# Cross-attention and mixture-of-experts block on eight cores: query normalisation of tiles 1 to 3 on ScalarE, and a new order of all statements

## The edit

Two things. **First**, `query_norm(t)` of tiles 1 to 3 goes from VectorE to ScalarE: instead of `(x - mean) * rstd` on VectorE, ScalarE computes `Identity(x * rstd + shift)` with `shift = -mean * rstd`, two instructions on a tile (6 in all), and VectorE computes the six columns of `shift` in one small new instruction, `query_shift`. Tile 0 stays as it was. **Second**, the lists of GpSimd, ScalarE, VectorE and TensorE are all put in another order. No other instruction is added, taken out or resized, the 46 constant matmuls included, though they stand elsewhere. In the compiled program there are now two `ACT_TABLE_LOAD`, since the first Gelu stands ahead of the first Tanh.

The diff, cut to its core: the new and the moved functions (`query_norm` and its counter, on ScalarE and on VectorE, and `query_shift`), then a piece of TensorE's list behind the gates of tile 0, then a piece of ScalarE's list at the first Gelu.

```diff
+        shift = sb("shift", [P, N])
...
-        s_xq = sem("s_xq")
+        s_xq = [sem("s_xq0"), sem("s_xq1")]
+        s_shift = sem("s_shift")
...
+            def query_norm(t):
+                act.wait_ge(s_shift, 1)
+                for c in range(C):
+                    n = C * t + c
+                    ins = a.activation(xq[:, n, :], xs[:, t, c, :], ACT.Identity, bias=shift[:, n:n + 1],
+                                       scale=rstd[:, n:n + 1])
+                ins.then_inc(s_xq[1], 1)
...
-                ins.then_inc(s_xq, 1)
+                ins.then_inc(s_xq[0], 1)
+
+            def query_shift():
+                n = slice(NB[0], N)
+                dve.wait_ge(s_xrstd[1], 1)
+                v.scalar_tensor_tensor(out=shift[:, n], in0=mv[:, n, 0], scalar=-1.0, in1=rstd[:, n],
+                                       op0=ALU.mult, op1=ALU.mult).then_inc(s_shift, 1)
...
             gates(0)
             warm_up(2)
             warm_up(2)
+            gates_t(0)
+            warm_up(1)
+            causal(0)
+            warm_up(1)
+            each(exp_powers)
             scores(0)
-            gates_t(0)
-            each(exp_powers)
...
             decay(2)
             decay(3)
-            square_turned(4, 1)
-            square_turned(4, 0)
-            route(0)
             gelu(0, 0, 0)
             gelu(0, 0, 1)
+            head_squares(1)
+            route(0)
             gelu(0, 1, 0)
             gelu(0, 1, 1)
```

More of the change, by code:

```diff
@@ L799, in _ @@
             softplus(0)
+            query_log()
+            query_rstd_later()
+            query_norm(1)
+            gate_rows_of(0)
+            exp_transposed(0)
+            exp_power(0)
+            query_norm(2)
+            decay(0)
+            query_norm(3)
+            least_normalizer(0)
+            exp_power(1)
             transposed(1)
+            transposed(2)
+            exp_transposed(1)
             query_heads(1, 0)
-            exp_power(0)
             query_heads(1, 1)
-            exp_transposed(0)
@@ L1417, in _ @@
+            head_sums(0)
+            safe_sums(0)
+            centred_heads(0)
+            series_term(0, 2)
+            exp_join(1, 0)
+            least_variance(0)
+            exp_join(1, 1)
+            series_term(0, 3)
+            square_sums(0)
+            head_variance(0)
             exp_join(1, 2)
-            tile_picks(1)
-            exp_join(1, 0)
+            exp_join(0, 1)
+            exp_join(0, 0)
+            head_scale(0)
             gate_bias(1)
-            negative_sums(0)
@@ L1914, in _ @@
+            exp_square_turn(1, 0)
+            exp_square_turn(1, 1)
+            exp_square(0, 2)
+            exp_square(2, 0)
+            exp_square(2, 1)
             exponents(1)
+            exp_square_turn(0, 2)
+            exp_square_turn(2, 0)
+            exp_square_turn(2, 1)
+            norm_t(0)
             least_normalizer(1)
-            exp_square(0, 2)
-            exp_square(1, 0)
-            exp_square_turn(1, 1)
+            exp_square(3, 1)
+            exp_square(3, 0)
@@ L1934, in _ @@
             scores(1)
-            exp_square_turn(3, 1)
-            exp_square_turn(3, 0)
-            exponents(3)
-            exp_square(2, 2)
             exp_square(4, 1)
             exp_square(4, 0)
-            scores(2)
+            causal(3)
+            exponents(3)
+            values(1)
+            exp_square(1, 2)
             hidden(0, 0, 0)
             hidden(0, 0, 1)
-            values(1)
+            scores(2)
             hidden(0, 1, 0)
@@ L2016, in _ @@
             hidden(2, 2, 1)
+            output(2, 1)
             sums_t(1)
[L2018 removed]
             hidden(2, 3, 0)
@@ L2023, in _ @@
             hidden(2, 4, 1)
-            norm_t(3)
             output(2, 3)
-            logits(3)
             hidden(2, 5, 0)
             hidden(2, 5, 1)
-            rotate(1)
+            norm_t(3)
+            output(2, 4)
+            weights_t(2)
             hidden(2, 6, 0)
             hidden(2, 6, 1)
-            output(2, 4)
+            logits(3)
+            hidden(2, 7, 0)
+            hidden(2, 7, 1)
             output(2, 5)
-            hidden(2, 7, 0)
-            weights_t(2)
-            hidden(2, 7, 1)
             output(2, 6)
```

537 lines of the change are left out of this document (254 added, 283 removed).

## The program it belongs to

```python
def block(x, ctx):
    q = layernorm(x)                                    # "normalised queries"
    ig, fg = gates(q, ctx)                              # (tokens, 4 heads) each
    cum = cumsum(log_sigmoid(fg))
    log_D = cum[:, None] - cum[None, :] + ig            # causal: -inf above the diagonal
    D = exp(log_D - max(log_D))
    C = q @ ctx.T / sqrt(32) * D                        # per head
    h = C / (max(|sum C|, exp(-max)) + 1e-6) @ ctx
    x = x + headnorm(h) * outnorm_weight
    xn = layernorm(layernorm(x)) * gamma + beta
    abel = gelu(xn @ abel_w + abel_b)
    w = softmax(top2(xn @ gate_w + gate_b))             # over 8 experts
    moe = sum_e w[e] * (gelu(xn @ ew1[e] + eb1[e]) @ ew2[e] + eb2[e])
    moe = moe @ expm(gens[0]) @ expm(gens[1]) @ expm(gens[2])
    g = sigmoid([abel, moe] @ gc_w + gc_b)
    return x + layernorm(x) + abel * (1 - g) + moe * g
```

## Where the time went without the edit

| what | us |
|---|---|
| median of 3 runs | 109.43 (108.59 to 109.59) |
| the profiled execution, its own time | 109.3 |
| span of its slowest core (core 5), first to last instruction | 107.4 |
| spans of the other cores | 106.0 to 106.6 |

### Its profile

The page is one execution under the profiler, slowest core; times in us unless marked ns, Lnnn a source line. Parts: engine busy times, 40 slices in busy tenths (PEclk is TensorE's granted clock), DMA queues, the critical chain, the costliest instruction groups (busy, mean ns, idle before and its releaser), DMA issues.

```text
span 107.4 us, 2603 instructions; the slowest of 8 cores (106.0 to 107.4 us)
## 1 busy us (share of the span) xinstructions
PE 99.8 (93%) x817; PEld 90.7 (84%) x817; DVE 75.6 (70%) x315; ACT 64.2 (60%) x178; POOL 41.4 (39%) x90
## 2 busy tenths in 40 slices
PE   6889999989999679999999999999999999999970
PEld 6897988955676479999999979999999999998950
DVE  5787998999766454397694778899627628579472
ACT  4065699567699964459754634755556456646340
POOL 8703002600550140797208837876602000675000
PEclk9999999999999967999999999999999999999998
DMA  2799999400000000000000000000000000101101
GB/s 66 202 248 278 283 295 316 196 3 3 0 6 0 0 0 0 0 3 6 0 0 3 6 0 0 0 9 0 3 0 0 0 6 0 49 0 49 55 0 49
DMA packets 2477, 5.73 MB, mean 53 GB/s; under 512 B 352, under 2 KB 1440, under 8 KB 2208
## 3 DMA queue, kind: packets, MB, share of 16 engines
q1 hardware_dynamic: 2464, 5.57, 17.4%
HBM read 5.05 MB, written 0.52 MB: 52 GB/s over the span
## 4 chain that ended last, share of the span: by engine, by line
PE 72%; DVE 12%; ACT 9%; issue 4%; POOL 1%; ACTq 0%; DVEq 0%
PE pb L1827 21%; PE pb L1811 7%; PE pb L1813 6%; PE pb L1812 6%; PE pb L1746 3%; DVE acc L1316 2%; PE pa L1671 2%; PE pa L1686 2%; PE pb L1660 2%; DVE xbd L1373 2%; PE pb L1728 2%; PE pa L1788 1%; PE pa L1851 1%; PE pb L1625 1%; PE pa L1849 1%
## 5 line engine op out<-in xcount | busy, mean ns | idle before, releaser
L761 ACT ACTIVATE hT<-pb,prm 128x256 f32<-128x256 f32 x64 | 27.9, 472 | 20.0 <-PE pb L1813 15.1
L1827 PE MATMUL pb<-w2s,hT 128*128 128x128 f32 x252 | 33.5, 279 | 0.0
L1827 PEld LDWEIGHTS pb<-w2s,hT 128*128 128x128 f32 x252 | 31.3, 196 | 0.0
L1811 PE MATMUL pb<-xnh,w1l 128*128 128x256 f32 x64 | 21.7, 339 | 1.8 <-ACT hT L761 1.8
L1316 DVE SCALAR_TENSOR_TENSOR acc<-pb,wr,acc 128x128 f32<-128x128 f32 x55 | 16.7, 344 | 5.7 <-PE pb L1827 5.5
L1812 PE MATMUL pb<-xnl,w1h 128*128 128x256 f32 x64 | 18.2, 285 | 0.0
L1813 PE MATMUL pb<-xnh,w1h 128*128 128x256 f32 x64 | 18.2, 284 | 0.0
L1811 PEld LDWEIGHTS pb<-xnh,w1l 128*128 128x128 f32 x64 | 12.4, 194 | 2.9 <-issue 2.3
L1812 PEld LDWEIGHTS pb<-xnl,w1h 128*128 128x128 f32 x64 | 12.5, 196 | 0.0
L1813 PEld LDWEIGHTS pb<-xnh,w1h 128*128 128x128 f32 x64 | 12.4, 193 | 0.0
L512 POOL TENSOR_TENSOR w1l<-w1f,w1h 128x256 fp32r<-128x256 f32 x8 | 5.7, 730 | 9.2 <-ACT w1h L712 9.2
(11 more groups left out here) (229 smaller groups left out, 213.8 us busy)
## 6 DMA issues: line engine op xcount, KB each, us to landing
w1f<-in_w SPq DMA_DIRECT2D x1, 1024.0 KB, 10.4
w2s<-in_w SPq DMA_DIRECT2D x1, 1024.0 KB, 14.7
vbd<-in_ctx_v SPq DMA_DIRECT2D x1, 792.0 KB, 13.5
xs<-in_x SPq DMA_DIRECT2D x1, 384.0 KB, 4.5
gmat<-in_gens SPq DMA_DIRECT2D x1, 384.0 KB, 6.1
cT<-in_ctx_t SPq DMA_DIRECT2D x1, 384.0 KB, 6.4
out<-res SPq DMA_DIRECT2D x3, 128.0 KB, 1.8
prm<-in_params SPq DMA_DIRECT2D x1, 287.0 KB, 12.0
```

What stands on the lines that cost most here:

```text
L761: a.activation(hT[:, e % 2, f, :], pb[:, f, 0:T], ACT.Gelu, bias=b1[:, HF * e + f:HF * e + f + 1]).then_inc(s_h, 1)
L1811: m.matmul(bank, w1l[:, e, cols], xnh[:, par, :], start=True, stop=False)
L1827: ins = m.matmul(output_bank(t, e, c), hT[:, e % 2, f, P * c:P * c + P], w2s[:, HF * e + f, :], start=(f == 0), stop=(f == HF - 1))
```

## Timing with the edit

The edit saved 2.8% of the run time.

The changed kernel takes 105.93 us (median of 4 runs, 105.86 to 106.24), the kernel before 109.01 us (median of 4, 108.57 to 109.59). The ratio is 0.9721, with a 95% interval of 0.9677 to 0.9765. The profiled execution of after took 105.87 us, the one of before 109.3. The forecast was 107.0 (range 105.9 to 108.7), 1.1 us too high: from the profiled execution of before the gain was to be 2.3 us and is 3.4. In some executions, whatever the kernel, the cores of a whole die run at a lower clock and take longer; these are called disturbed here, and the ratios leave them out, as they do executions of over 1.5% above the fastest of their kernel.

The account below looks back on a forecast made before the run. TensorE, busy 93% of the span, was taken to bound the kernel, leaving its idle time and clock to win: 109.3 - 1.9 (seam) + 0.4 (given back) - 0.8 (clock) = 107.0 us, range 105.9 to 108.7.

Parts of the forecast that it names:

- rival 4: Table load worth more than its record, an unseen drain saved too: at most 1.2 us more, 105.8 us; chance 0.04.
- the 0.35 us put off: At the seam on TensorE: one squaring and one turn of the third exponential done later, taking 0.35 us off the gain.
- part 3: New order of the start: tile 0's gates ahead of its scores; start ends on ScalarE at 34.2, not 34.8: -0.6 us.
- the 0.4 us given back: Behind the seam: TensorE waits 0.35 us at tile 1's norm and 0.1 to 0.25 at one Gelu, +0.4 us.
- part 4: Behind the seam: tile 1's GpSimd norm chain, late behind the Tanh, makes TensorE wait: +0.4 us.
- part 2: Six normalisations on ScalarE: 0.47 us each, 2.8 us in all; VectorE rid of 2.3 us.
- Part 1: Ahead of the first Gelu on ScalarE: one table load less and the Tanh behind two Gelus, -1.5 us.
- My walk: The new lists followed with the old rows' durations, to output(1, 0): 1.5 us ahead of an undisturbed core.
- Rival 2: Behind the seam: GpSimd chain swallows the gain, TensorE waits at tile 1, only the clock stays: 108.5 us; chance 0.16.
- Part 5: Clock behind the seam: with 0.3 us idle instead of 1.63 no core drops, giving back 0.8 us.
- Rival 1: Clock not won: TensorE, busy 60% from about 22 to 26 us, lets a core drop: 107.8 us; chance 0.15.
- Rival 3: Slower, ScalarE's start too full: normalisations at 0.57 us each, none in idle time: 111.8 us; chance 0.07.

Follow-up runs that it names:

- the kernels with fewer products: Changed kernel without three products of constants between the gates of tiles 1 to 3: 108.84 us; without two more around tile 0's causal product too: 108.77 us.

## Afterwards

### Why the prediction was right, and where it was wrong

**The number.** 105.93 us lies at the very edge of the stated range and below the forecast's own 106.3 to 107.6. By the number alone it is nearest to rival 4's 105.8, which the rows below exclude. Parts 1, 3 and 5 held. Two terms failed, the 0.35 us put off (part 3) and the 0.4 us given back (part 4), both on the side of a smaller gain; and part 2 was right in size and wrong in what it meant.

**Part 1 held.** The load and the Tanh were put at 1.5 us; putting them back costs 1.5. The Trainium skill, "ScalarE: Activation LUTs", section "What ACT_TABLE_LOAD costs", adds a drain to every switch. Here the rows have the load starting 0.02 us behind the last decay and the Gelu 0.01 us behind its load, and the first Gelu comes 2.4 us earlier where 2.1 was forecast and rival 4 wanted 3.5: rival 4 fell.

**Part 2's price held, its meaning was missed.** The operation takes 483 ns where 0.47 us was forecast. The Trainium skill, "ScalarE: Activation LUTs", section "What ACT_TABLE_LOAD costs", also says that an ACTIVATE takes 186 ns, 93 more for each pointer operand and 0.833 per column: an estimate of 479 ns from its figures for 128 columns, and the row agrees. But I booked VectorE's 2.3 us as relief beside the path. It is on the path: tile 0's scan, series and `ct` follow each other on VectorE, and putting the six back costs 1.0 or 1.3 us at the first Gelu, by the place. My walk contained this, since it was made by the new lists, so the forecast of the start didn't suffer. The explanation did: it credited the order, and the order alone is worth 0.1 to 0.4.

**Part 3 held up to its last step.** The xn of tile 0 was put at 28.1 and starts at 28.15 (mean of the cores), the gates of tiles 1 to 3 were to come 1.5 us later and do (20.70 for the last, after 19.21). The first Gelu was forecast at 35.5 and starts at 35.47 (mean); `hidden(0, 1, 0)` was to come 2.25 us earlier and comes 2.28 earlier. The wait ahead of it is gone altogether, where 0.3 was forecast. The step that failed is the next one, "less 0.35 put off". I subtracted the squaring and the turn as if TensorE had no room for them behind the seam. From the seam to the end core 2 needs (as in the earlier trace rows, before and then after):

```profile
38.42:106.10 67.68, 64.01 (x560) 61.44 (x560) 45.63 (x190) 37.08 (x99) 30.34 (x58) 1.00 0.03 9
```

```profile
36.24:103.70 67.46, 64.09 (x565) 61.65 (x563) 44.31 (x191) 36.83 (x100) 28.55 (x58) 1.00 0.03 9
```

More records and 0.08 us more busy time fit into 0.22 us less (on the mean of the cores, core 5 of before left out, 67.7 and 67.6). Part of the room is in a late stretch (before, then after):

```profile
94.42:98.42 4.00, 3.79 (x33) 3.60 (x33) 3.44 (x12) 2.32 (x7) 2.15 (x3) 1.00 0.10 35
```

```profile
92.24:96.24 4.00, 4.00 (x37) 4.00 (x37) 2.17 (x10) 2.25 (x6) 2.10 (x3) 1.00 0.10 33
```

All the cores of before that kept their clock have these 0.2 us of idle time, and those of after don't. That it closes because the late tiles' work is ahead by then is my reading; no run isolates it.

**Part 4 failed.** It gave back 0.4 us and nothing is given back. It rested on the GpSimd chain starting late behind the Tanh and on VectorE held till 39.5. `hrs` does start at 38.15, behind the expert weights, and VectorE does wait for it until 39.86. But the chain ends in time: tile 1's `yh` runs from 44.13 to 44.73, and `norm_t(1)` at 44.84 finds it done, with 0.1 us to spare. On every core of after TensorE is busy all 24.00 us from 36 to 60. The walk added up waits of a tenth or three on engines that are not full and booked them on TensorE. Rival 2, the whole gain swallowed there, fell with it.

**Part 5 held**: 0.8 us forecast, 0.9 us between the two kinds of executions of before, and 0.9 as the difference between the gains of the slowest core and of one that kept its clock. The runs with the wait filled and lengthened show the cause. The Trainium skill, "TensorE: Matmul & The Clock Gate", section "HAM oscillation — how this bites in real kernels", puts the fall down to idle gaps. The trace agrees at the seam, where the granted clock is 0.50 behind a wait of 2.34 us. Length alone doesn't decide it, since core 2 kept 1.00 behind the same wait. And at 21 us the clock fell on a core whose TensorE was busy 3.89 of 4.00 us, so long idle time in the record is not the only thing to look for.

**The sum with what was measured**: 2.3 at the seam, 0.1 behind it, 0.9 for the clock make 3.3 of the 3.4 us; the forecast had 1.9, -0.4 and 0.8. Both misses have one sign: the 0.35 us took TensorE to be full behind the seam, and the 0.4 us passed other engines' delays on to it. Rival 1, a low clock elsewhere, did not come to pass, and its premise was off: from 22 to 26 us TensorE was busy 3.44 us of 4.00 (core 2), not 60%. Yet three small products are all that stand between this order and a fall. Rival 3 needs the old order: there the normalisations do block ScalarE's copies, and the kernel was 3.4 and 3.5 us slower than with them on VectorE, some 2 us of it by late work and the rest by falls of the clock, ahead of which, where a trace shows it, TensorE had waited for the late queries.

### What to carry to other kernels

Moving work to the engine that has idle time pays only if the order makes room for it: ask which chain the freed engine carries, and what stands behind the moved work on the other. An order and a move that were found together are to be valued together, as a square of four kernels; one alone showed next to nothing here, the other a loss.

When the metric is the slowest of several cores, look at the clock of each core in each execution. A wait that costs 1.6 us costs another 0.9 if it takes one core's clock along, and products of constants in a gap can be the cheaper choice. A core that kept its clock shows what the work costs, and the slowest core what the clock adds.

### What the runs showed of the hardware that I had not expected

The clock can fall without a long wait. With three products of constants fewer among the gates' products, core 0 went to about 1.2 GHz at 21 to 22 us. In the four us ahead of it TensorE had been busy 3.89 us, where core 2 of after is busy all 4.00. Core 1, with the same list, was busy 3.90 there and kept its clock. Why the one and not the other, no run tells.

And a fall costs mostly by how long it lasts. Behind the seam of before the clock was low from 38 to 42 us and took 1.3 us from core 5 (107.4 against 106.1). At the start of the kernels with fewer products it was low from 22 to 29 us on core 0 of the first, which ended 2.3 us behind the mean of its neighbours, and from 20 to 31 us on cores 3 and 5 of the second, which ended 3.4 and 3.2 us behind. That is about a third of a us for each us at the lower clock in all three. In the kernel with the wait lengthened it was more: core 6, low from 37 to 45 us, ended 3.2 us behind core 2.
